# The first iteration's weighted sum moved into its tile's own slot, gates moved to ScalarE, turns and sums reordered

### What is the reference?

```python
logits = _gelu(xf @ router_w1 + router_b1) @ router_w2 + router_b2   # top 2 of 8
for _ in range(2):
    ctrl = experts(ctx)            # shared one, and the two chosen
    a, b, g = split(ctrl)
    v_next = sigmoid(a) * v - softplus(b) * (x - mu)
    x_next = x + 0.1 * sigmoid(g) * v_next
    # weighted over the three branches (w3), then
    integrated = integrated + halt * (x_next - integrated)
    v = v + halt * (v_next - v)
refined = _gelu(integrated @ refine_w1 + refine_b1) @ refine_w2 + refine_b2
out = xf + integration_weight * refined
```

### What was edited?

`weighted` runs in the slot of its own tile, after the output of o, on the softplus of t, which ScalarE now takes ahead of that of m. The products of m stand behind the first masks of n. The gates of m (three rows of 256) go from VectorE to ScalarE, behind its first unit, except at the end of the run. TensorE turns xf ahead of the last expert of t, and routes and turns x1 ahead of that expert's end and low parts; ScalarE copies xf ahead of the refinement functions of o and x1 ahead of the last unit of t. GpSimd's sums wait for the mask of the selection instead of for xf.

```diff
...
@@ -411,7 +412,7 @@
                     state_lo(n, 0, x1T, x1h_sb, x1l_g, f)
                 if f.exists():
-                    passed(pool, xf_v, f)
+                    passed(pool, mask_v, f)
                     passed(pool, y_v, f, back=NX)
                     TT(base[f.x][:, :], h2[:, :], xf[f.s][:, :], ALU.add).then_inc(bs_g, 1)
                     passed(pool, bs_g, f)
@@ -679,22 +680,18 @@
                 if o.exists() and t.exists():
                     refine_in(o)
+                if f.exists():
+                    passed(pe, xf_v, f)
+                    for q in range(KD):
+                        last = nc.tensor.transpose(pd[:, q * P:(q + 1) * P], xf[f.s][:, q * P:(q + 1) * P], ident)
+                    last.then_inc(xfT_ps, 1)
+
                 if t.exists():
                     passed(pe, hm1_v, t, per=3)
                     passed(pe, u1_sb, t, per=BR, step=1)
                     if t.low == 0:
                         pe.wait_ge(set_dve, 3)
                     expert_hi(ctl[0], 1, t, hm1_v, 0, 2 * D)
-
-                if f.exists():
-                    passed(pe, xf_v, f)
-                    for q in range(KD):
-                        last = nc.tensor.transpose(pd[:, q * P:(q + 1) * P], xf[f.s][:, q * P:(q + 1) * P], ident)
-                    last.then_inc(xfT_ps, 1)
-
-                if t.exists():
-                    expert_end(ctl[0], 1, t, en1_v, 2 * D)
-                    expert_lo(ctl[0], 1, t, hl1_g, eb1_sb, u1_ps, 2 * D)
                 if f.exists():
                     passed(pe, xfT_sb, f)
@@ -710,6 +707,10 @@
                     elif f.exists():
                         passed(pe, scan_v, f)
                     turned(n)
+
+                if t.exists():
+                    expert_end(ctl[0], 1, t, en1_v, 2 * D)
+                    expert_lo(ctl[0], 1, t, hl1_g, eb1_sb, u1_ps, 2 * D)
                 if f.exists():
                     passed(pe, rh_sb, f)
@@ -903,13 +904,13 @@
             def softplus_of(m, t):
                 nc.scalar.preload_act_table_set("softplus")
-                if m.exists():
-                    passed(act, u2_sb, m, per=BR)
-                    AF(rb[m.s][:, :, :], rb[m.s][:, :, :], ACT.Softplus).then_inc(sp2_sb, 1)
                 if t.exists():
                     passed(act, u1_sb, t, per=BR)
                     passed(act, x1_v, t, back=1)
                     AF(pq[:, :, 0, :], rb[t.s][:, :, :], ACT.Softplus).then_inc(sp1_sb, 1)
+                if m.exists():
+                    passed(act, u2_sb, m, per=BR)
+                    AF(rb[m.s][:, :, :], rb[m.s][:, :, :], ACT.Softplus).then_inc(sp2_sb, 1)
             def table_of_gelus():
@@ -965,6 +966,17 @@
                    ctl_t[:, D:kinds * D].rearrange("p (a d) -> p a d", a=kinds - 1), ACT.Tanh, scale=0.5)
                 AF(rb[tile.s][:, j, :], ctl_t[:, 0:D], ACT.Copy).then_inc(done, 1)
+            def gates(m):
+
+                passed(act, u2_sb, m, per=BR)
+                passed(act, tw_sb, m)
+                passed(act, w3_v, m)
+                passed(act, prod_v, m, back=1)
+                for j in range(BR):
+                    w = w3[m.s][:, j:j + 1]
+                    last = AF(gw[:, j, :], tan[m.s][:, 1, j, :], ACT.Identity, scale=w, bias=w)
+                last.then_inc(gate_sb, 1)
+
             def halts(tile, col, th, halt_ps, done):
                 passed(act, halt_ps, tile)
@@ -999,6 +1011,8 @@
                         act.wait_ge(set_pool, 4)
                     passed(act, sums_v, t, back=NS)
                     unit(t, 0, u1_sb, u1_ps, ctl[0], 2)
+                    if m.exists():
+                        gates(m)
                 if o.exists() and t.exists():
                     passed(act, rl1_ps, o, back=1)
@@ -1012,6 +1026,13 @@
                     end_hi(t, 1, hm1_v, eb1_sb)
                     unit(t, 1, u1_sb, u1_ps, ctl[1], 2)
+                if f.exists():
+                    passed(act, e_ps, f, back=1, per=2)
+                    passed(act, rh_ps, f, back=1)
+                    passed(act, xfl_g, f, back=1)
+                    state(xfT, pd, D, f, xfT_ps, xfT_sb)
+                    state_hi(1, pd, f, xfh_sb, f)
+
                 if o.exists():
                     if m.exists() and not n.exists():
                         softplus_of(m, t)
@@ -1021,18 +1042,10 @@
                     refine_units(o)
                 if f.exists():
-                    passed(act, e_ps, f, back=1, per=2)
-                    passed(act, rh_ps, f, back=1)
-                    passed(act, xfl_g, f, back=1)
-                    state(xfT, pd, D, f, xfT_ps, xfT_sb)
-                    state_hi(1, pd, f, xfh_sb, f)
                     passed(act, rh_ps, f)
                     AF(rh[:, :], pd[0:HID, 0:P], ACT.Gelu, bias=pv("b1r", HID)).then_inc(rh_sb, 1)
                     if f.low == 0:
                         routed_weight()
-
-                if t.exists():
-                    unit(t, 2, u1_sb, u1_ps, ctl[0], 2)
                 if n.exists() and t.exists():
                     passed(act, e_ps, f, back=1, per=2)
@@ -1040,6 +1053,9 @@
                     state(x1T, pc, 2 * D, n, x1T_ps, x1T_sb)
                     if f.exists():
                         state_hi(0, pc, n, x1h_sb, f)
+
+                if t.exists():
+                    unit(t, 2, u1_sb, u1_ps, ctl[0], 2)
                 if t.exists():
                     if e.exists():
@@ -1285,6 +1301,9 @@
                 if m.low == 0:
                     dve.wait_ge(set_pool, 4)
                 passed(dve, u2_sb, m, per=BR)
+                if m.low < NT - 2:
+                    passed(dve, gate_sb, m)
+                    return
                 for j in range(BR):
                     last = V.tensor_scalar(gw[:, j, :], tan[m.s][:, 1, j, :], 1.0, w3[m.s][:, j:j + 1], ALU.add, ALU.mult)
                 link(last)
@@ -1296,7 +1315,8 @@
             def products(m):
                 passed(dve, sp2_sb, m)
-                link(V.tensor_tensor(tan[m.s][:, 1, :, :], rb[m.s][:, :, :], gw[:, :, :], ALU.mult))
+                V.tensor_tensor(tan[m.s][:, 1, :, :], rb[m.s][:, :, :], gw[:, :, :], ALU.mult).then_inc(prod_v, 1)
+                passed(dve, prod_v, m)
             def summed(m):
@@ -1344,9 +1364,6 @@
                     link(V.bn_stats(st[:, :], h2[:, :]))
                     passed(dve, rs2_g, f, back=1)
                     V.bn_aggr(mv2[:, :], st[:, :]).then_inc(mv2_v, 1)
-
-                if n.exists() and t.exists():
-                    weighted(n)
                 if f.exists():
                     passed(dve, rs2_g, f)
@@ -1395,15 +1412,15 @@
                 if o.exists() and t.exists():
                     output(o)
-                if m.exists() and not last_in and not t.newest():
-                    products(m)
-                if t.newest():
+                if t.exists():
                     weighted(t)
                 if n.exists() and t.exists():
                     shared_lo(n, s2_sb, sh2, sab2, sl2_v)
                     mask_hi(n, 0, 0, f, hm2_v, u1_ps, -1)
                 if t.newest():
                     moved(t)
+                if m.exists() and not last_in and not t.newest():
+                    products(m)
                 if z.exists():
                     passed(dve, score_ps, z)
@@ -1437,7 +1454,8 @@
                     part_lo(f, 1, gh1_sb, gl1_v, hl1_g)
                     passed(dve, tw_sb, f)
                     V.tensor_scalar(w3[f.s][:, 1:2], tw[:, :], homsw, homsw, ALU.mult, ALU.add)
-                    link(V.tensor_scalar(w3[f.s][:, 2:3], tw[:, :], nomsw, homsw, ALU.mult, ALU.add))
+                    V.tensor_scalar(w3[f.s][:, 2:3], tw[:, :], nomsw, homsw, ALU.mult, ALU.add).then_inc(w3_v, 1)
+                    passed(dve, w3_v, f)
                 if e.exists():
                     passed(dve, h_sb, e)
```

More of the change, by code:

```diff
@@ L271, in audio_layer @@
          x1h_sb, s2_sb, th2_sb, u2_sb, x2T_sb, rg_sb, sp1_sb, sp2_sb, gh1_sb, gh2_sb,
-         rgh_sb, eb1_sb, eb2_sb) = (
+         rgh_sb, eb1_sb, eb2_sb, gate_sb) = (
             sem(n) for n in ("ex_sb eT_sb h_sb xfT_sb xfh_sb rh_sb tw_sb mT_sb me_sb s1_sb e_sb th1_sb u1_sb x1T_sb "
                              "x1h_sb s2_sb th2_sb u2_sb x2T_sb rg_sb sp1_sb sp2_sb gh1_sb gh2_sb "
-                             "rgh_sb eb1_sb eb2_sb").split())
+                             "rgh_sb eb1_sb eb2_sb gate_sb").split())
         (smax_v, mv1_v, xn_v, scan_v, mv2_v, xf_v, dif_v, mask_v, hm1_v, x1_v, hm2_v,
-         x2_v, y_v, gl1_v, gl2_v, pq1_v, sl1_v, sl2_v, en1_v, en2_v, rinv_v, sums_v) = (
+         x2_v, y_v, gl1_v, gl2_v, pq1_v, sl1_v, sl2_v, en1_v, en2_v, rinv_v, sums_v, w3_v, prod_v) = (
             sem(n) for n in ("smax_v mv1_v xn_v scan_v mv2_v xf_v dif_v mask_v hm1_v x1_v hm2_v "
-                             "x2_v y_v gl1_v gl2_v pq1_v sl1_v sl2_v en1_v en2_v rinv_v sums_v").split())
```

(2 more changed lines are left out.)

### Where does the old version spend its time?

How to read it: one execution, slowest core, us unless ns; L and a number is a source line. 1 busy time by engine, 2 the same in 40 slices (tenths; PEclk the granted TensorE clock), 3 DMA queues, 4 the chain that set the end, 5 groups by cost and what they waited for, 6 DMA issues and landing times.

```text
span 784.1 us, 14261 instructions
## 1 busy us (share of the span) xinstructions
PE 739.9 (94%) x4516; PEld 618.8 (79%) x4516; DVE 668.8 (85%) x1496; ACT 540.5 (69%) x1293; POOL 358.3 (46%) x438
## 2 busy tenths in 40 slices
PE   5767989999999999999999999999999999999995
PEld 3545877887887888888888888888888878878884
DVE  3848679899899898898898898898898898899863
ACT  3664665876876876876876867867867867767664
POOL 1426335455454454464464464454554455454310
PEclk9886979999999999999999999999999999999998
DMA  8300000000000000000000000000000000000000
GB/s 329 114 15 1 8 1 2 20 21 2 21 10 13 21 3 20 21 1 21 22 2 20 23 1 20 21 3 20 22 1 21 7 2 8 9 1 8 9 1 20
DMA packets 11610, 17.26 MB, mean 22 GB/s; under 512 B 1232, under 2 KB 10504, under 8 KB 11024
## 3 DMA queue, kind: packets, MB, share of 16 engines
q1 hardware_dynamic: 11536, 16.35, 6.1%
HBM read 13.20 MB, written 3.15 MB: 21 GB/s over the span
## 4 chain that ended last, share of the span: by engine, by line
PE 54%; DVE 20%; ACT 13%; issue 10%; POOL 2%; DMA 1%; SPq 0%; DVEq 0%; ACTq 0%; POOLq 0%
PE ctl L494 14%; PE ctl L510 6%; DVE hm_hi L1228 3%; DVE work L1270 3%; PE ctl L500 2%; PE pa L592 2%; PE ctl L471 2%; PE ctl L513 2%; PE cd L592 2%; PE cd L471 2%; ACT L905 2%; ACT L916 2%; ACT L1046 2%; DVE x L1280 2%; PE cd L665 2%
## 5 line engine op out<-in xcount | busy, mean ns | idle before, releaser
L374 POOL TENSOR_TENSOR hm_lo<-gl,mexp 128x256 fp32r<-128x256 f32 x144 | 121.2, 866 | 159.9 <-DVE gl L1242 156.6
L494 PE MATMUL ctl<-w2e_hi,hm_hi 128*128 128x512 f32 (+1 forms) x432 | 160.8, 382 | 0.1
L494 PE MATMUL ctl<-w2e_lo,hm_hi 128*128 128x512 f32 (+1 forms) x432 | 150.4, 360 | 0.0
L964 ACT ACTIVATE work<-ctl 128x256 f32<-128x256 f32 (+1 forms) x144 | 70.0, 486 | 69.9 <-PE ctl L513 60.3
L1228 DVE TENSOR_TENSOR hm_hi<-ge,mexp 128x256 fp32r<-128x256 f32 x144 | 89.4, 636 | 23.4 <-ACT ge L945 21.6
L494 PEld LDWEIGHTS ctl<-w2e_hi,hm_hi 128*128 128x128 f32 x432 | 82.1, 190 | 25.2 <-DVE hm_hi L1228 8.3
L510 PE MATMUL ctl<-w2e_hi,hm_lo 128*128 128x512 f32 (+1 forms) x432 | 100.1, 357 | 0.0
L494 PEld LDWEIGHTS ctl<-w2e_lo,hm_hi 128*128 128x128 f32 x432 | 82.3, 191 | 10.5
L510 PEld LDWEIGHTS ctl<-w2e_hi,hm_lo 128*128 128x128 f32 x432 | 74.6, 188 | 13.5 <-POOL hm_lo L374 0.2
L380 POOL TENSOR_TENSOR rg_lo<-rg,rg_hi 128x512 fp32r<-128x512 f32 x23 | 32.4, 1408 | 65.1 <-ACT rg_hi L901 65.1
L966 ACT ACTIVATE work<-ctl 128x256 f32<-128x256 f32 x144 | 54.5, 379 | 0.0
(11 more groups left out here) (210 smaller groups left out, 2079.1 us busy)
## 6 DMA issues: line engine op xcount, KB each, us to landing
work<-params_dram SPq DMA_DIRECT2D x3, 1152.0 KB, 12.7
xT<-turned_dram SPq DMA_DIRECT2D x24, 128.0 KB, 2.2
out_dram<-y SPq DMA_DIRECT2D x24, 128.0 KB, 1.7
xa<-x_dram SPq DMA_DIRECT2D x16, 128.0 KB, 2.2
par<-params_dram SPq DMA_DIRECT2D x1, 1280.0 KB, 10.4
work<-params_dram SPq DMA_DIRECT2D x2, 512.0 KB, 11.2
xa<-x_dram SPq DMA_DIRECT2D x8, 119.0 KB
par<-params_dram SPq DMA_DIRECT2D x1, 512.0 KB, 15.9
```

The lines of the kernel that those rows point to most:

```text
L374: TT(hm[1][:, j, c, :], gl[:, c, part, :], pairs(tile, j, c), ALU.mult).then_inc(done, 1)
L494: mm(dst[:, a:z], hm[0][:, j, c, :], w2e[i][:, c, a:z], start=(c == 0 and i == 0), stop=False)
L964: AF(tan[tile.s][:, 1:kinds, j, :], ctl_t[:, D:kinds * D].rearrange("p (a d) -> p a d", a=kinds - 1), ACT.Tanh, scale=0.5)
```

### How fast was the old version?

| | before |
|---|---|
| median of 3 runs | 780.69 us (780.43 to 785.15) |
| the profiled execution | 785.93 us, span 784.1 us |
| TensorE busy | 739.9 us, 94% |
| VectorE busy | 668.8 us, 85% |
| ScalarE busy | 540.5 us, 69% |
| GpSimd busy | 358.3 us, 46% |

### What was predicted before the run?

The prediction took a loop of waits from xf through TensorE, ScalarE and VectorE to the next xf as the bound; 0.76 + 0.95 - 1.21 = 0.50 us a slot, about 12 us over 24 tiles, gave 793 us, range 762 to 810.

### Did it help?

Change in run time: +0.89%.

The kernel took 790.1 us, the median of 4 runs (788.58 to 794.19), against 781.14 us before in the same comparison: a ratio of 1.0089, 95% interval 1.0062 to 1.0117. It became slower by 0.9%.

What follows compares the result with a forecast made beforehand.

Steps and rivals of the forecast that it cites:

- The weighted sum: On VectorE, moved to where it waits for ScalarE's softplus and units; the prediction counted nothing for it.
- The gain of xf: On VectorE, xf starts when GpSimd's power is done, without the weighted sum ahead: 1.21 us a slot saved.
- The refinement functions of ScalarE behind its copy of xf: On ScalarE, only a 1.01 us pause ahead of the router's function takes some up: 0.76 us a slot added.
- The products behind the first masks: On VectorE, formerly run while waiting for ScalarE's units, now in the chain to the next xf: 0.95 us added.

### Why was the prediction right in the time and wrong in its steps?

The prediction said 793 us, in a range from 762 to 810 us that takes in both signs; the kernel took 790.1 us, and a slot grew by 0.38 us where it said 0.50 us. It held slower by over 1% the likeliest (0.46) and gave the class of the outcome, within 1%, the least (0.20). That the sum came so close is luck: each of its terms came out otherwise, and the cost that was there is in none of them.

**The weighted sum was counted as free; the path in which it now stands is the main cause.** The prediction put it where VectorE waits for ScalarE anyway. That step failed. In its new place the sum begins when the softplus of t is done and stands in front of the low part of the shared units, which TensorE needs next. It lasts 3.9 us there (410.10 to 413.98 us in the trace); the shared units are ready on ScalarE 1.19 us before VectorE takes them. TensorE stood still 0.78 us in each slot, 0.11 us before, and its matmuls' wait for that part, 0.79 us a slot, accounts for it. With VectorE's products (the multiplication of 128x768 numbers for the tile two slots back, 0.95 us) put in front of the shared part as well, that wait of TensorE and the slot each grew by 1.01 us and the kernel took 813.37 us: what is added there is paid.

The weighted sum need not carry this cost alone. The path starts at TensorE's end part of the last expert of t, and the change also moved the turn of x1 and the router's first product ahead of that end. Behind it TensorE had 9.49 us of other matmuls before it came to the shared part (404.75 to 414.24 us), and now has 8.16 us (405.40 to 413.56 us), while the path takes 8.96 us (405.40 to 414.36 us). No run put the weighted sum alone, or TensorE's order alone, back in its old place, so how the cost divides between the two stays open.

**GpSimd's sums were left out of the sum.** These are four operations on 128x256 numbers each. Moved behind the selection, they run beside the weighted sum and lengthen its first two steps from 0.96 and 0.49 us to 1.43 and 0.85 us. With these sums cut to one column those two steps were back at 0.96 and 0.49 us and the kernel took 784.71 us. The page "SBUF — State Buffer" of the Trainium skill, section "SBUF: two separate sides", says that VectorE's instructions with two inputs from SBUF (against a GpSimd instruction that reads SBUF) or in a two-port mode and GpSimd's take a shared pair of ports in turn, each for a whole instruction. The trace agrees: not only the weighted sum grew, the last of GpSimd's four sums took 1.47 us beside it, where the three before it took 0.73 to 0.74 us. The place that the sums left gained by it: the selection took 4.41 us beside them before (407.53 to 411.94 us) and 3.48 us after (405.75 to 409.23 us), but VectorE then waited 0.53 us for the softplus of t, so the gain did not reach the slot.

**The gain of xf was set at 1.21 us; the step itself gained more, and TensorE could use less.** The prediction let xf start when GpSimd's power, the last small step of the normalisation, is done, without the weighted sum ahead of it. From the end of the statistics to the start of xf, VectorE's scaled output of the normalisation, it was 2.98 us before (429.48 to 432.46) and 0.93 us after (429.84 to 430.77), 2.05 us less, since GpSimd's two small steps ahead of it also became quicker. But TensorE is still busy with the refinement's first product when xf is done, 0.32 us early. What the slot could get of it is at most the 0.43 us that TensorE's weight load for xf had waited, with about 0.16 us of that for x1, and the matmuls ran on through part of these waits: TensorE's busy time fell by 0.30 us a slot.

**The refinement functions of ScalarE behind its copy of xf were to cost 0.76 us; the trace shows no cost.** ScalarE was through with them and still waited 0.16 us for TensorE ahead of the last unit of t. With them put back in front, the kernel took 804.28 us, since TensorE then waited 0.91 us a slot for the copy.

**The products behind the first masks were to cost 0.95 us; alone they showed almost none of it.** VectorE's stretch from the start of the shared part to the end of the statistics for xf grew by only 0.23 us, from 15.59 us (413.89 to 429.48) to 15.82 us (414.02 to 429.84). Between the masks at its start VectorE had waited 0.46 and 0.27 us for ScalarE's units before; after, these waits are gone, so most of the products' time was idle before. Cut to one column alone they left 787.34 us. Only with GpSimd's sums cut too did they weigh: 784.71 us became 768.35 us, and a slot 29.92 us became 29.18 us. They stand in a second chain on VectorE, nearly as long as the first: from the shared part through masks, products and VectorE's sums to the next normalised input and the last mask.

So the cause of the 0.9% is the wait for the shared part behind the weighted sum: 0.67 us more standstill of TensorE a slot, less 0.30 us of its busy time. Behind it the second chain stands so close that moving the shared part ahead of the last accumulation of the weighted sum left 791.08 us: the weight loads' wait for it fell from 0.98 to 0.19 us a slot, and waits for masks and their end part, 0.48 and 0.45 us, took its place. With both chains shortened, by leaving out all but one column of GpSimd's sums and of the products, the kernel took 768.35 us and TensorE was busy without a pause.

### What carries over to other kernels?

When work is moved to another place in an engine's list, follow two paths to the instruction behind it in that list: that instruction's own input, and the moved work, from the input that it waits for. Here the second was 1.19 us longer, and idle time on the same engine elsewhere in the slot did not help. Where two chains are almost equal, cutting either alone shows little; cut both in one run before a change is judged to be free. A wait of weight loads is not yet time lost: read the time in which no matmul runs beside it.

### What did the runs show of the hardware?

GpSimd's smallest steps were quicker where VectorE stood idle: the one-column addition ahead of the power took 0.81 us beside VectorE's weighted sum before and 0.19 us after, with VectorE waiting, and the power 0.80 and 0.55 us. Before, VectorE's small instructions of the selection ended just behind GpSimd's sums:

```profile
409.67 0.73 POOL L420 TENSOR_TENSOR u<-xf,par 128x256 f32<-128x256 f32 x1
...
409.78 0.65 DVE L1378 SCALAR_TENSOR_TENSOR chosen<-count,need,tied 128x8 f32<-128x8 f32 x1
```

This one ended 0.03 us behind the sum (410.40 and 410.43 us), and so did those ahead of it and behind it, of 0.67 and 0.66 us; after, with no sum beside them, the three took 0.23, 0.17 and 0.17 us. On VectorE the 512-column multiplication by a weight took 0.49 us alone and 0.85 us beside a GpSimd sum. The two accumulations behind it, which start when GpSimd's sums have ended (412.44 against 412.12 us), took the same 1.54 us with those sums and without.
